# Taking the unread products out of the tail of a recommendation-tower kernel

### Which function is being tuned?

```python
x = layer_norm(dense_t @ Wd.T, gd, bd)
y = layer_norm(jnp.einsum('bnd,ed->bne', sparse_t, Ws), gs, bs)
y = jnp.einsum('bne,pn->bep', y, Wsi)
y = layer_norm(y, gsi, bsi)
y = jnp.swapaxes(y, 1, 2)
T = jnp.concatenate([x[:, None, :], y], axis=1)
Z = jnp.einsum('bnd,bmd->bnm', T, T)
Zflat = Z[:, TRIL_I, TRIL_J]
out = layer_norm(Zflat @ Wl.T, gl, bl)
...
h = jnp.concatenate([z, r_dense_t], axis=1)
h = jnp.maximum(h @ W_top1 + b_top1, 0.0)
h = jnp.maximum(h @ W_top2 + b_top2, 0.0)
y = h @ W_top3
```

### What was edited?

The four calls of `keep_busy`, the function itself and its list of counts are taken out. With the first call goes its wait for the last copy out of `ps_j`. Nothing else differs.

```diff
-        FILLERS = (5, 2, 1, 1)
...
-            def keep_busy(n):
-
-                if n == 0:
-                    pe.wait_ge(mix_copied, SLOTS)
-                for c in range(FILLERS[n]):
-                    nc.tensor.matmul(ps_j[:], eye_sb[:], d1[:, c % HK, :], start=True, stop=True)
-
...
             project_bank(15)
-            keep_busy(0)
             turn_out(2)
             z_step(15)
             layer_1(2)
             layer_2(2)
             interact(3)
             layer_3(2)
-            keep_busy(1)
             turn_out(3)
-            keep_busy(2)
             layer_1(3)
-            keep_busy(3)
             layer_2(3)
             layer_3(3)
```

### What did one profiled run look like?

The page is one execution under the profiler, slowest core; times in us unless marked ns, Lnnn a source line. Parts: engine busy times, 40 slices in busy tenths (PEclk is TensorE's granted clock), DMA queues, the critical chain, the costliest instruction groups (busy, mean ns, idle before and its releaser), DMA issues.

```text
span 186.6 us, 4525 instructions
## 1 busy us (share of the span) xinstructions
PE 157.5 (84%) x1809; PEld 102.4 (55%) x1809; DVE 112.0 (60%) x227; ACT 83.2 (45%) x178; POOL 101.0 (54%) x108
## 2 busy tenths in 40 slices
PE   0096997989796969999998899999977989869984
PEld 0085563564465555567785463779546454654463
DVE  1698915724887682667787845896788484410310
ACT  3002074246965550456469243657575615511312
POOL 2777777777777777777777777777700000000000
PEclk9999999999999655899999969999999699999999
DMA  5713543333432122111111311101111000020000
GB/s 184 266 21 82 127 111 69 87 86 90 110 84 58 24 62 67 25 28 23 29 32 28 87 37 28 32 21 33 31 40 40 0 0 4 4 70 0 0 0 0
DMA packets 6623, 9.91 MB, mean 53 GB/s; under 512 B 2659, under 2 KB 3379, under 8 KB 6502
## 3 DMA queue, kind: packets, MB, share of 16 engines
q1 hardware_dynamic: 3226, 6.16, 11.5%
q0 software_dynamic: 3328, 3.41, 8.6%
q10 hardware_dynamic: 50, 0.06, 0.2%
HBM read 8.32 MB, written 0.00 MB: 45 GB/s over the span
## 4 chain that ended last, share of the span: by engine, by line
POOL 40%; PE 28%; issue 15%; DVE 7%; ACT 5%; DMA 2%; ACTq 1%; DVEq 0%
POOL emb L367 40%; PE ps_m L1103 5%; PE ps_j L1112 3%; PE ps_m L1127 3%; PE ps_p L1058 3%; PE ps_j L1040 2%; PE ps_z L1073 2%; PE ps_t L1103 2%; PE ps_m L1135 2%; ACTq L435 1%; DVE p_var L776 1%; DMA emb<-in_tables,row_index 1%; ACT sq_p L418 1%; DMA rows_sb<-in_rows_at 1%; PE ps_u L1027 1%
## 5 line engine op out<-in xcount | busy, mean ns | idle before, releaser
L367 POOL DMA_INDIRECT emb<-in_tables,row_index x104 | 100.8, 969 | 34.3 <-issue 31.4
L776 DVE TENSOR_REDUCE p_var<-sq_p 128x32 f32<-128x1024 f32 x16 | 19.5, 1220 | 19.6 <-ACT sq_p L418 19.4
L1040 PE MATMUL ps_j<-wsi_c,rows_n 128*128 128x192 f32 (+4 forms) x128 | 23.4, 330 | 3.2 <-DVE rows_n L767 3.2
L1040 PEld LDWEIGHTS ps_j<-wsi_c,rows_n 128*128 128x128 f32 x128 | 21.1, 207 | 6.8 <-DVE rows_n L767 5.7
L426 ACT ACTIVATE z_rows<-ps_z,consts_sb 32x264 f32<-32x264 f32 x48 | 22.6, 471 | 1.4 <-PE ps_z L1073 1.0
L793 DVE TENSOR_TENSOR items<-ps_p,p_rstd 128x512 f32<-128x512 f32 x32 | 20.6, 686 | 0.6
L1058 PE MATMUL ps_p<-mix,ws_g 64*128 64x512 f32 x64 | 20.7, 728 | 0.0
L418 ACT ACTIVATE sq_p<-ps_p 128x1024 f32<-128x1024 f32 x16 | 16.4, 1026 | 8.0 <-PE ps_p L1058 7.5
L1027 PE MATMUL ps_u<-gram,emb_t 64*128 64x64 f32 x208 | 16.5, 298 | 2.3 <-ACT emb_t L399 2.2
L1027 PEld LDWEIGHTS ps_u<-gram,emb_t 64*128 64x128 f32 x208 | 14.4, 205 | 5.6 <-ACT emb_t L399 3.0
L1073 PEld LDWEIGHTS ps_z<-items 128*32 128x32 f32 x1024 | 12.5, 121 | 8.6 <-issue 7.2
(11 more groups left out here) (102 smaller groups left out, 177.9 us busy)
## 6 DMA issues: line engine op xcount, KB each, us to landing
emb<-in_tables,row_index POOLq DMA_INDIRECT x104, 2.4
w_sb<-in_w SPq DMA_DIRECT2D x3, 256.0 KB
consts_sb<-in_consts SPq DMA_DIRECT2D x1, 663.0 KB, 4.1
dense_wd<-in_dense SPq DMA_DIRECT2D x1, 640.0 KB, 5.3
w_sb<-in_w SPq DMA_DIRECT2D x1, 512.0 KB, 6.2
w_sb<-in_w SPq DMA_DIRECT2D x4, 128.0 KB
wl_sb<-in_wl_slots SPq DMA_DIRECT2D x1, 320.0 KB
z_qp<-z_rows SPq DMA_DIRECT2D x4, 80.0 KB
```

The lines of the kernel that those rows point to most:

```text
L367: pool.indirect_dma_start(out=emb[:, i, c, h, :], out_offset=None, in_=tables, in_offset=bass.IndirectOffsetOnAxis(ap=row_index[:, at:at + ...
L776: nc.vector.tensor_reduce(p_var[:, s % 2, :].rearrange("p (h s) -> p h s", h=HALF), sq_p[:].rearrange("p h (s q) -> p h s q", q=PR), AX.X, ...
L1040: mm = nc.tensor.matmul(out[:, o0:o0 + nb, :], rows_n[:, i % 2, c].rearrange("p h d -> p (h d)"), wsi_c[:, SPC * c + b0:SPC * c + b0 + nb, :],
```

### What were the times without the change?

| what | value |
|---|---|
| time, median of 3 runs | 188.49 us (186.54 to 189.37) |
| the profiled execution's own time; its span | 188.38 us; 186.6 us |
| TensorE busy, share of the span | 157.5 us, 84% |
| VectorE, ScalarE, GpSimd busy | 112.0, 83.2, 101.0 us |
| mean granted TensorE clock | 0.945 |
| granted clock from 148 us to the end | 1.00 |
| `keep_busy` blocks, start and length | 155.53, 4.56 us; 173.25, 1.98 us; 175.43, 1.02 us; 179.62, 1.02 us |
| what each block stands before, start | `turn_out(2)` 159.92 us; `turn_out(3)` 175.07 us; `layer_1(3)` 176.84 us; `layer_2(3)` 181.23 us |
| TensorE's other work on the chain of waits from 160.4 us to the end | about 16 us |

### What was expected?

The last 31 us were taken as bound by TensorE handing sample tiles to VectorE and ScalarE and back. From 188.5 us, minus 0.7 direct gain, plus 2 and 1.5 for clock falls, gives 191.3 us, range 188.2 to 196.0.

### What happened to the run time?

Run time went up by 2.9%.

The changed kernel took 191.50 us, the median of 4 runs (190.19 to 192.14), beside 187.51 us of the kernel before (4 runs, 185.43 to 189.37). The ratio is 1.0287, with a 95% interval of 1.0182 to 1.0393. It leaves out runs over 1.5% above the fastest of their kernel, two of the four of before, so it is above the quotient of the two medians, 1.021. Timed again beside 11 runs of before it was 1.0131 (1.0026 to 1.0235). Over all runs of the study the medians are 191.0 us (10 runs) and 188.3 us (50 runs).

A forecast was written before the change was run, and what follows sets the result against it.

The forecast's parts named there:

- first gap: Idle time of about 4.3 us before the third tile's layer 1: clock falls to half, costing about 2 us.
- direct gain: Tail of the kernel: without the products, waiting work starts sooner, saving 0.7 us before any clock loss.
- the smaller one: Second block, two products, 1.98 us: said to delay the last transposes by about 0.2 us.
- third and fourth block: Last two blocks of products: they end before TensorE's next input is there, so worth 0 us.
- The larger part: First block, 4.56 us: without it transposes move ahead of the last Z step, layer 1 starting about 0.5 us sooner.
- The Z copies on ScalarE: Copies behind the last Z step: said to start about 0.5 us sooner without the first block.
- second gap: Gap of about 3.5 us before the last layer 1: clock falls, costing 1.5 us, less sure.
- strongest rival: Tail: clock stays low to the end, adding 13.4 us, about 201 us; slower by over 2% had chance 0.40.
- likeliest case: Whole kernel: time within 2% of the kernel before, chance 0.57, with 191.3 us predicted.

### Why the prediction held, and which of its terms were off

The main cause is TensorE's clock. The products did no useful work, but they filled two gaps in which TensorE waits for VectorE and ScalarE: the first ahead of the last Z step, 4.21 us once the five products are gone, and the second ahead of the fourth tile's layer 1, 3.5 us with about 0.5 us of transposes in it. Without the products the granted clock fell from 1.00 to 0.50 (2.4 to 1.2 GHz) in the first gap and again 0.8 us behind the second, and each time the layer 1 that follows ran largely at the lower level. In the traced execution the tail (from the last item projection to the last copy) grew by 2.66 us, from 30.53 to 33.19 us. The pieces add up: the last Z step +0.34 (0.77 to 1.11 us), layer 1 of the third tile +1.77 (2.94 to 4.71), layer 1 of the fourth +1.63 (2.94 to 4.57), together 3.74 us, less 1.08 us that was gained between them.

- **The direct gain was forecast at 0.7 us, in two parts; the smaller one was wrong.** The prediction gave 0.2 us for the second block (two products), as if it delayed the fourth tile's transposes by that. It did not: from the start of `interact` to these transposes it was 6.73 us with the block and 6.70 without, a gain of 0.03 us. The transposes had started at 175.07 us, only 0.08 us after their input was complete at 174.99 (174.31 plus 0.68); the chain of waits puts their start at 175.24, and the difference from there to 174.99 is about the 0.2. That the third and fourth block hold nothing up, as forecast, was borne out: with the last three blocks left out and the clock at 1.00, the tail was 30.53 us, as with them.
- **The larger part, 0.5 us for the first block (five products), was about right for layer 1 and too large for the tail.** With this block cut to four products and put behind the transposes it stood ahead of, layer 1 started 0.67 us sooner, counted from the start of the tail, but the tail was only 0.38 us shorter, as ScalarE's relu stands behind three DMA issues that regroup the Z rows.
- **That the gain came to 1.08 us in the change itself was not foreseen.** In the kernel before, the third tile's layer 1 is not what layer 2 waits for last; the same DMA issues are. A longer layer 1 covers that wait: from the end of layer 1 to the start of layer 2 the third tile needed 1.85 us before and 1.44 us after, so 0.41 us of what the slow clock cost was given back. Another 0.62 us came from layer 1 starting right behind the Z step, 0.05 us from an earlier Z step. The Z copies on ScalarE, forecast to start about 0.5 us sooner, started 0.02 us sooner (7.00 against 7.02 us into the tail), since the Z step itself took longer.
- **The first gap was forecast at 2 us and cost 2.1 us** (0.34 plus 1.77) in one trace and 1.8 us in a second one of the same kernel (Z step 1.11, layer 1 4.43 us). It is the dependable part. In all four traces in which this gap was open or held only 16-column products, the clock fell there; in all four in which it was filled, it did not. With the last three blocks put back and the first left out, the tail was 31.27 us and the time 1.0077 of before (1.0023 to 1.0131).
- **The second gap was forecast at 1.5 us and as less sure, and cost 1.63 us in both traces of the changed kernel.** Open, it lost the clock in three of four traces: twice in the changed kernel, 0.8 and 0.5 us into the last layer 1, and once in two executions of a kernel with the first block alone put back, in the gap itself, where the last layer 1 took 4.30 us. That this same program kept the clock in one execution (2.94 us) and lost it in another shows that more than the program decides; what, these traces do not show. Nor do they show that an earlier fall plays no part: in all three traces that lost the clock here it had fallen earlier in the tail too (in the first gap, or at 171 us), and in the one that kept it, it had not. Where the second gap held products, whole or 16 columns wide, a fall in the first gap brought no second one with it, and the last layer 1 stayed at 2.94 us.
- **In the first gap it is the work that counts, not the instructions.** With all nine products in place but 16 columns wide instead of 512, layer 1 of the third tile took 4.98 us, and the time was 1.0099 of before (1.0054 to 1.0144). For the second gap this is not shown, as the last layer 1 kept its 2.94 us in that trace.
- **The strongest rival, a clock that stays down to the end at about 201 us, did not come.** The clock was back at 1.00 by about 166 us after the first fall and about 183 us after the second. The about 16 us of work that this rival slowed down were said to lie on the chain of waits; they take in the third tile's layer 1 (2.94 us), which is not on that chain before, and 13.6 us are.
- **The likeliest case, slower but within 2%, is not decided by the ratio.** The first timing gave 1.0287 (1.0182 to 1.0393), a second one 1.0131 (1.0026 to 1.0235); over all runs the medians are 191.0 and 188.3 us, 2.8 us or 1.5% apart, near the tail's 2.66 and 2.38 us (33.19 and 32.91 against 30.53). That the forecast of 191.3 us lies so near the first timing's 191.50 is in part luck: 0.4 us too little for the direct gain stands against 0.2 us too little for the two falls, and runs of one kernel spread over more than that. The two traced executions differ by 3.76 us, of which 1.11 us lie ahead of the tail: the last item projection started at 155.58 us after and at 154.47 before. The program up to there is the same in every kernel here, and yet this start lay between 152.55 and 157.73 us in eight traces, with half-clock stretches of other lengths and partly in other places; so a few runs differ by more than the change is worth.

The Trainium skill, page "TensorE: Matmul & The Clock Gate", section "Part 1: The HAM clock gate (the "warmup" mystery)", says that "the default state is throttled, and activity releases the throttle", with two levels of the clock, half and full. The traces here agree: 0.50 and 1.00, with values between only in slices in which it changed, such as 0.67 from 159 to 160 us. The same section of the Trainium skill says that the monitor which sets this clock by TensorE's activity does not start anew with the kernel, so that the same kernel meets it at another point each time. That fits the second gap, which in one kernel lost the clock in one execution and kept it in another, but no run here shows it to be the reason.

### What carries over to other kernels?

Where TensorE hands a short chain to other engines and back, read the granted clock beside the busy share before taking out work that nobody reads: here 4.6 us of unread products in a gap kept the following layer at 2.94 us instead of 4.4 to 5.0. Price such a gap by the work right behind it, since the clock came back while that work ran, and not by all that is left. Put filler behind, not ahead of, work that is ready, and compare the stretch that was changed, since the time of the whole kernel here varied by more than the effect.

### What did the runs show of the hardware that was not expected?

A fall need not come in the gap. In both traces of the changed kernel the clock was still 1.00 when the last layer 1 began and fell 0.8 and 0.5 us into it, in the middle of dense work. In another trace, of the kernel with the first block alone, it fell at 171.0 us, 1.3 us after TensorE had taken up work again behind a gap of 1.85 us, with dense work on both sides. The same gap of 1.85 us in two other traces, and one of 2.14 us in a third, were not followed by a fall.

And the clock did not come back as soon as TensorE was busy: in the kernel after it was low from about 159.3 to 166.2 us, though the Z step and layer 1 kept TensorE busy from 161.4 us on.
